# A decoder layer on one core: last softmax sums by TensorE, and statistics of three batches inside the units of the first attention

## The diff under test

The statistics of the first norm are taken tile by tile. Those of batches 0 and 1 come at the end of slots 14 to 17 and 22 to 25, one tile a slot; those of batch 2 at the end of slots 30 and 31, two tiles a slot. Variances, root and factors of all three batches are then made at once, in the drain; those of batch 3 come at the start of the second attention, with its statistics ahead of that loop. The factors of the first three batches and the even tiles of batch 0 come before VectorE's output additions of step (34, 1), and the two transposes of batch 0 move from step (34, 3) to (34, 2).

The sums of the last unit are no longer added up by GpSimd and split: TensorE multiplies all eight float32 blocks of exponentials with a float32 column of ones, 32 products of 128x128 with 128x1, and adds over the key blocks in `bank_a`. VectorE inverts them one step (slot 34, step 2) earlier in the program order than before (slot 35, step 0).

```diff
@@ -90,29 +90,32 @@
                                      for k, shape in (("mv", [P, n, 2]), ("st", [P, n, 6]), ("rs", [P, 4, n])))
         self.x = [x_acc[:, t * C:(t + 1) * C] for t in range(n)]
 
-    def statistics(self, dve, b):
-        sm, own = self.sm, range(b * NT, (b + 1) * NT)
-        for t in own:
-            dve.bn_stats(self.st[:, t, :], self.x[t]).then_inc(sm["stats"], 1)
-        for t in own:
-            dve.wait_ge(sm["stats"], t + 1)
-            dve.bn_aggr(self.mv[:, t, :], self.st[:, t, :]).then_inc(sm["aggr"], 1)
-        dve.wait_ge(sm["aggr"], b * NT + NT)
-        dve.tensor_scalar(self.rs[:, 0, b * NT:(b + 1) * NT], self.mv[:, b * NT:(b + 1) * NT, 1], EPS, None, ALU.add
-                          ).then_inc(sm["var"], 1)
-    def root(self, act, b):
-        own = slice(b * NT, (b + 1) * NT)
-        act.wait_ge(self.sm["var"], b + 1)
-        act.activation(self.rs[:, 1, own], self.rs[:, 0, own], ACT.Sqrt).then_inc(self.sm["root"], 1)
-    def factors(self, dve, b):
-        sm, own = self.sm, slice(b * NT, (b + 1) * NT)
-        dve.wait_ge(sm["root"], b + 1)
-        dve.reciprocal(self.rs[:, 2, own], self.rs[:, 1, own]).then_inc(sm["inv"], 1)
-        dve.wait_ge(sm["inv"], b + 1)
+    def statistics(self, dve, t):
+        dve.bn_stats(self.st[:, t, :], self.x[t]).then_inc(self.sm["stats"], 1)
+    def moments(self, dve, t):
+        dve.wait_ge(self.sm["stats"], t + 1)
+        dve.bn_aggr(self.mv[:, t, :], self.st[:, t, :]).then_inc(self.sm["aggr"], 1)
+    def variances(self, dve, b, count):
+        own = slice(b * NT, (b + count) * NT)
+        dve.wait_ge(self.sm["aggr"], (b + count) * NT)
+        dve.tensor_scalar(self.rs[:, 0, own], self.mv[:, own, 1], EPS, None, ALU.add).then_inc(self.sm["var"], count)
+    def root(self, act, b, count):
+        own = slice(b * NT, (b + count) * NT)
+        act.wait_ge(self.sm["var"], b + count)
+        act.activation(self.rs[:, 1, own], self.rs[:, 0, own], ACT.Sqrt).then_inc(self.sm["root"], count)
+    def factors(self, dve, b, count):
+        sm, own = self.sm, slice(b * NT, (b + count) * NT)
+        dve.wait_ge(sm["root"], b + count)
+        dve.reciprocal(self.rs[:, 2, own], self.rs[:, 1, own]).then_inc(sm["inv"], count)
+        dve.wait_ge(sm["inv"], b + count)
         dve.scalar_tensor_tensor(self.rs[:, 3, own], self.mv[:, own, 0], -1.0, self.rs[:, 2, own], ALU.mult, ALU.mult
-                                 ).then_inc(sm["shift"], 1)
+                                 ).then_inc(sm["shift"], count)
 
     def even(self, engine, b):
 
@@ -285,11 +288,18 @@
         def bridge_at(t, i):
-            return {(34, 3): (*TURN2, CONTEXT2), (35, 0): (SELF2,), (35, 1): (QUERIES2,), (35, 2): (KEYS2,)}.get((t, i), ())
+            return {(34, 2): TURN2, (34, 3): (CONTEXT2,), (35, 0): (SELF2,), (35, 1): (QUERIES2,), (35, 2): (KEYS2,)}.get((t, i), ())
             return {(0, 3): 1, (2, 0): 2, (3, 0): 3}.get((t, i))
+        def statistics_at(t, i):
+            b, n = divmod(t - 14, PAIRS)
+            if i < 3 or not 0 <= b < B - 1 or n >= (NT if b < 2 else NT // 2):
+                return ()
+            return (b * NT + n,) if b < 2 else (b * NT + 2 * n, b * NT + 2 * n + 1)
@@ -490,13 +500,24 @@
                 mm.then_inc(sm["pe_o"], 1)
+            def last_sums():
+                u = UNITS - 1
+                pe.wait_ge(sm["act_s"], 8 * UNITS)
+                pe.wait_ge(sm["act_rows"], 2 * UNITS)
+                pe.wait_ge(sm["ones"], 2)
+                for h in range(2):
+                    for qb in range(NT):
+                        for kb in range(NT):
+                            n = h * NT + qb
+                            mm = pe.matmul(bank_a[:, n:n + 1], pt[:, (8 * u + 2 * kb + h) % RING, qb * P:(qb + 1) * P], ones32[:, :],
+                                           start=kb == 0, stop=kb == NT - 1)
+                mm.then_inc(sm["pe_sum"], 1)
             def sums(u):
-                if u < UNITS - 1:
-                    pe.wait_ge(sm["pool_lo"], 2 * u + 2)
-                else:
-                    pe.wait_ge(sm["dve_lo"], 2)
+                pe.wait_ge(sm["pool_lo"], 2 * u + 2)
                 if u == 0:
-                    pe.wait_ge(sm["ones"], 1)
+                    pe.wait_ge(sm["ones"], 2)
                     turned.done(pe)
@@ -537,7 +558,7 @@
                     pe.wait_ge(sm["dve_b"], 8 * UNITS)
                 elif e == 2:
-                    pe.wait_ge(sm["act_rows"], 2 * UNITS)
+                    pe.wait_ge(sm["dve_r"], UNITS)
                 else:
@@ -582,7 +603,7 @@
                     if i == 0 and 0 <= t - 2 < UNITS:
                         rows(t - 2)
-                    if i == 0 and 0 <= t - 4 < UNITS:
+                    if i == 0 and 0 <= t - 4 < UNITS - 1:
                         sums(t - 4)
@@ -593,6 +614,8 @@
                     for e in bridge_at(t, i):
                         bridge(e)
+                    if (t, i) == (UNITS + 2, 2):
+                        last_sums()
@@ -719,7 +742,7 @@
                     for n in {(0, 3): (2, 3), (1, 1): (4, 5), (1, 2): (6, 7)}.get((t, i), ()):
                         split_w(n)
-                    if i == 2 and 0 <= t - 3 < UNITS:
+                    if i == 2 and 0 <= t - 3 < UNITS - 1:
                         high_sum(t - 3, 0)
@@ -733,7 +756,7 @@
                         split_w2(t // 10)
                     if (t, i) == (34, 0):
-                        norm.root(act, 0)
+                        norm.root(act, 0, B - 1)
                     if (t, i) == (34, 1):
@@ -763,10 +786,6 @@
                                              ).then_inc(second.sm["dve_self" if e == SELF2 else "dve_cross"], 1)
-            def low_sum(h):
-                dve.wait_ge(sm["act_ps"], 2 * UNITS - 1 + h)
-                dve.tensor_tensor(psh[h][:, 1, :], ps[h][:, :], psh[h][:, 0, :], ALU.subtract).then_inc(sm["dve_lo"], 1)
             def far_line(kb):
@@ -815,7 +834,8 @@
                 if u > 1:
                     dve.wait_ge(sm["act_x"], 4 * u - 4)
-                dve.reciprocal(r[u % 2][:, :, :].rearrange("p h t -> p (h t)"), bank_e[0][:, 0:2 * NT]).then_inc(sm["dve_r"], 1)
+                dve.reciprocal(r[u % 2][:, :, :].rearrange("p h t -> p (h t)"), (bank_a if u == UNITS - 1 else bank_e[0])[:, 0:2 * NT]
+                               ).then_inc(sm["dve_r"], 1)
@@ -836,6 +856,9 @@
                 for i in range(NT):
                     u = t - 2 if i > 0 else t - 3
+                    if (t, i) == (34, 1):
+                        norm.factors(dve, 0, B - 1)
+                        norm.even(dve, 0)
                     if i == 2 and 0 <= t - 3 < UNITS:
@@ -862,19 +885,22 @@
                         dve.wait_ge(sm["cst2"], 3 * DMA)
                         dve.tensor_scalar(second.bias[:, :], second.braw[:, :], WS, None, ALU.mult).then_inc(sm["bias"], 1)
-                    if (t, i) == (UNITS + 2, 2):
-                        low_sum(0)
-                        low_sum(1)
-                    if (t, i) == (33, 3):
-                        norm.statistics(dve, 0)
-                    if (t, i) == (34, 1):
-                        norm.factors(dve, 0)
-                        norm.even(dve, 0)
+                    for n in statistics_at(t, i):
+                        dve.wait_ge(sm["pool_x"], 4 * (n // NT * PAIRS + PAIRS - 1) + n % NT + 1)
+                        norm.statistics(dve, n)
+                        if n > 0:
+                            norm.moments(dve, n - 1)
+                    if (t, i) == (32, 3):
+                        norm.moments(dve, (B - 1) * NT - 1)
+                        norm.variances(dve, 0, B - 1)
                     for e in bridge_at(t, i):
                         bridge(e)
+                    if (t, i) == (UNITS + 2, 2):
+                        invert(UNITS - 1)
         def gpsimd(pool):
             pool.memset(ones[:, :], WS).then_inc(sm["ones"], 1)
+            pool.memset(ones32[:, :], WS).then_inc(sm["ones"], 1)
@@ -920,9 +946,9 @@
                     if 0 <= u < LAST:
                         add_out(u, (i + 3) % 4)
-                    if i == 3 and 0 <= t - 2 < UNITS:
+                    if i == 3 and 0 <= t - 2 < UNITS - 1:
                         add_exponentials(t - 2, 1)
-                    if i < 2 and 0 <= t - 3 < UNITS:
+                    if i < 2 and 0 <= t - 3 < UNITS - 1:
                         add_exponentials(t - 3, i + 2)
@@ -1574,10 +1600,10 @@
                 if 0 <= n - FILL < FILLS:
                     make(n - FILL)
+                if n - FILL == 1:
+                    norm.root(act, B - 1, 1)
                 if 0 < n - FILL < B:
-                    norm.root(act, n - FILL)
-                if 1 < n - FILL <= B:
-                    norm.odd(act, n - FILL - 1)
+                    norm.odd(act, n - FILL)
                 u, i = unit_at(n, ROWS_AT)
@@ -1636,6 +1662,11 @@
             dve.memset(bank_o[:, :], 0.0).then_inc(sm["cleared"], 1)
```

(15 more changed lines are left out.)

## What the kernel has to compute

```python
 def _L0_attn_ref(x, emb_weight, qkv_w, o_w):          # 16 heads of 64
        qkv = (x @ qkv_w.T).reshape(B, S, 3, N_HEAD, HEAD_DIM)
        q, k, v = (qkv[:, :, i].transpose(0, 2, 1, 3) for i in range(3))
        bias = emb_weight[_rel_buckets(S)].transpose(2, 0, 1)[None]
        attn = jax.nn.softmax(jnp.einsum('bhqd,bhkd->bhqk', q, k) * HEAD_DIM ** -0.5 + bias, axis=-1)
        a = jnp.einsum('bhqk,bhkd->bhqd', attn, v).transpose(0, 2, 1, 3).reshape(B, S, N_HEAD * HEAD_DIM)
        return a @ o_w.T
    x = _layernorm(x + _L0_attn_ref(x, ...), axis=-1)      # float32 [4, 512, 256]
    x = _layernorm(x + _L0_xattn_ref(x, ctx_512, ...), axis=-1)   # causal self + cross attention, 16 heads of 16
    x = _layernorm(x + _L0_ffn_ref(x, ...), axis=-1)       # 3 of 8 experts for each batch
    return x
```

## Baseline

| what | value |
|---|---|
| three runs | 1251.63 us median, 1248.38 to 1265.25 |
| profiled execution: time, span | 1253.7 us, 1251.9 us |
| mean granted clock of TensorE | 0.982 |
| TensorE matmul busy | 1166.5 us (93%) |
| VectorE busy | 919.2 us (73%) |
| ScalarE busy | 819.8 us (65%) |
| GpSimd busy | 530.4 us (42%) |
| chain that ended last | PE 79%, DVE 11%, issue 5%, ACT 4%, DMA 1% |

### One profiled run, no edit

How to read it: one execution, slowest core, us unless ns; L and a number is a source line. 1 busy time by engine, 2 the same in 40 slices (tenths; PEclk the granted TensorE clock), 3 DMA queues, 4 the chain that set the end, 5 groups by cost and what they waited for, 6 DMA issues and landing times.

```text
span 1251.9 us, 25141 instructions
## 1 busy us (share of the span) xinstructions
PE 1166.5 (93%) x8869; PEld 529.5 (42%) x8869; DVE 919.2 (73%) x2371; ACT 819.8 (65%) x1579; POOL 530.4 (42%) x533
## 2 busy tenths in 40 slices
PE   6699999999999999977899999999988899999998
PEld 2333434444444444324422323322333366666666
DVE  2577777777777777766888988878976668656564
ACT  3566666666666666643578787777766867666663
POOL 0987778888888888854211211121211140000000
PEclk9899999999999999987999999989999999999999
DMA  6634333433333322103122122112100531323200
GB/s 200 185 91 122 93 97 83 116 84 83 82 85 84 82 83 84 44 10 90 45 61 74 55 59 71 44 52 78 43 27 12 192 135 68 123 97 123 97 18 17
DMA packets 82482, 102.77 MB, mean 82 GB/s; under 512 B 12626, under 2 KB 74066, under 8 KB 82358
## 3 DMA queue, kind: packets, MB, share of 16 engines
q1 hardware_dynamic: 81174, 100.64, 27.2%
q10 hardware_dynamic: 160, 0.39, 0.1%
q0 software_dynamic: 1024, 0.13, 0.1%
HBM read 65.14 MB, written 10.68 MB: 61 GB/s over the span
## 4 chain that ended last, share of the span: by engine, by line
PE 79%; DVE 11%; issue 5%; ACT 4%; DMA 1%; POOL 0%; ACTq 0%; SPq 0%; DVEq 0%
PE a_s L1359 10%; PE a_o L489 9%; PE a_m L1345 7%; PE a_a L432 7%; PE a_o L1278 7%; DVE a_mx L1667 5%; PE a_s L479 5%; PE a_m L1233 5%; PE a_s L480 4%; PE a_a L442 3%; PE a_e L529 3%; PE a_s L1260 3%; PE a_a L166 3%; PE a_m L455 3%; PE a_s L1345 2%
## 5 line engine op out<-in xcount | busy, mean ns | idle before, releaser
L1667 DVE TENSOR_REDUCE a_mx<-a_m 128x1 f32<-128x512 f32 (+3 forms) x512 | 272.1, 583 | 48.6 <-PE a_m L1233 34.9
L1492 ACT ACTIVATE a_pt<-a_s 128x512 f32<-128x512 f32 (+3 forms) x512 | 235.8, 518 | 88.6 <-PE a_s L1260 87.2
L677 ACT ACTIVATE a_pt<-a_s 128x512 f32<-128x512 f32 x256 | 149.5, 597 | 166.1 <-DVE a_s L806 138.6
L797 DVE CUSTOM_DVE_ANT_0 a_junk<-a_m,a_rtile 128x512 f16<-128x512 f32 x256 | 167.2, 686 | 8.1 <-issue 8.1
L887 POOL TENSOR_TENSOR a_ps<-a_ps,a_pt 128x512 f32<-128x512 f32 x128 | 159.7, 1271 | 0.0
L489 PE MATMUL a_o<-a_pt,a_v 128*64 128x512 f32 x512 | 138.1, 617 | 2.6 <-DVE a_a L811 2.5
L1913 POOL TENSOR_SCALAR_AFFINE_SELECT a_pt<-a_pt 128x512 f32<-128x512 f32 x64 | 40.6, 634 | 205.3 <-ACT a_pt L1492 205.3
L806 DVE TENSOR_TENSOR a_s<-a_s,a_near 128x218 f32<-128x218 f32 (+1 forms) x256 | 107.8, 432 | 15.0 <-PE a_s L480 12.4
L786 DVE TENSOR_TENSOR a_nat<-a_a,a_nat 128x512 f16<-128x512 f32 x64 | 44.2, 691 | 89.7 <-ACT a_nat L649 89.7
L479 PE MATMUL a_s<-a_q,a_k 128*128 128x512 f16 x256 | 99.2, 387 | 6.4 <-issue 2.2
L899 POOL TENSOR_TENSOR x_acc<-x_acc,a_part 128x256 f32<-128x256 f32 x120 | 87.2, 727 | 31.7 <-DVE x_acc L828 31.1
(11 more groups left out here) (300 smaller groups left out, 2615.2 us busy)
## 6 DMA issues: line engine op xcount, KB each, us to landing
a_rtile<-lines SPq DMA_DIRECT2D x32, 448.0 KB, 3.9
a_q<-a_nat SPq DMA_DIRECT2D x192, 64.0 KB
a_k<-a_nat SPq DMA_DIRECT2D x192, 64.0 KB
a_vy<-in_Wa SPq DMA_DIRECT2D x12, 1024.0 KB, 4.9
a_vy<-in_Wb SPq DMA_DIRECT2D x12, 1024.0 KB, 7.2
a_qk<-halves SPq DMA_DIRECT2D x40, 128.0 KB, 2.7
halves<-a_held SPq DMA_DIRECT2D x16, 256.0 KB, 2.2
halves<-a_held SPq DMA_DIRECT2D x32, 128.0 KB, 2.4
```

What stands on the lines that cost most here:

```text
L677: act.activation(pt[:, n % RING, ::-1], bank_s[j % 2][:, :], ACT.Exp, scale=SC1 / QS).then_inc(sm["act_s"], 1)
L797: dve.tensor_tensor_reduce(junk[h][:, :], bank_m[h][:, :], rtile[:, u % 3, h, qb * P:qb * P + S], -1 / MAXROW, 3e38, ALU.add, ALU.min, mx[ ...
L1492: act.activation(pt[g % 4][:, h, first:], bank_s[(32 * u + j) % 3][:, first:], ACT.Exp, scale=SC2 / QS).then_inc(sm["act_s"], 1)
L1667: dve.tensor_reduce(mx[u % 2][:, qb, to:to + 1], bank_m[j % 3][:, 0:keys], AX.X, ALU.max).then_inc(sm["dve_b"], 1)
```

## Measured

The kernel now needs 0.95% more time.

The change made the kernel slower: 1263.04 us median (1258.35 to 1268.65) against 1249.84 us (1247.1 to 1265.25), a ratio of 1.0095 with a 95% interval of 1.0075 to 1.0115. The ratio stands for about 12 us; the two medians lie 13.2 us apart. The profiled execution took 1260.14 us with a span of 1258.4 us. The mean granted clock of TensorE went with it: 0.971 on average over the launches of the changed kernel, 0.979 over 57 launches of the kernel before that were timed beside the experiments.

The account below looks back on a forecast made before the run. It took the first attention's drain, a short serial chain between VectorE and TensorE, to bound the kernel where the change acts; 1.8 + 0.7 + 1 + 1.5 + 3 - 1 = 7 us off 1251.6 gives 1244.6 us, 8 in 10 between 1238 and 1251.

Parts of the forecast that it names:

- The float32 products: End of the drain: 32 products at 0.13 us each, 4.2 us, in idle time, replace the split sums; net gain 1 us.
- the rest of the span: Outside the drain's serial chain: set by TensorE and hardly changes; no size given.
- a gain of 1.5 us: Drain, five microseconds from 555 us: TensorE kept busy, so its clock should not fall to 0.50; 1.5 us gained.
- Statistics out of slot 33: Drain: four statistics, aggregates and variance leave slot 33, where TensorE then idles 1.83 us; 1.8 us gained.
- 1 us was charged: Inside the units: twelve added statistics, with aggregates about 5.3 us on VectorE, mostly vanish beside TensorE; 1 us lost.
- Transposes earlier: Drain: the norm of batch 0 is followed at once by its transposes; 0.7 us gained.
- Start of the second attention: Behind the barrier: VectorE's 6.0 us from statistics to maxima is halved, with three batches gone; 3 us gained.
- The strongest way to the other side: Drain and full units: products take two or three times the estimate, statistics delay bias additions by 5.3 us; about 1256 us.

## Review

### Why the prediction was wrong

The measured outcome is a kernel that is about 12 us slower (ratio 1.0095), where 7 us less were forecast. Two causes make it up: 32 float32 products that hold TensorE for 10.59 us and bring the barrier of all engines between the two attentions later, and a lower clock of TensorE that falls mostly behind that barrier. With the last unit's sums put back alone the kernel took 1257.6 us: of the loss 5.5 us went with them, and 7.2 us over the 1250.3 us of the old kernel stayed, although the barrier then came no later than before (517.1 us after the first exponential of the first attention, 516.8 before). So the part that does not need the products is the larger one.

**The float32 products were mis-sized, by a factor of 2.5.** The prediction took 32 products at the 0.13 us of a float32 transpose, 4.2 us, and held that they fit into time in which TensorE was idle, for a net gain of 1 us. The waits of TensorE that went away with the old sums were 2.38 and 1.30 us. Each product is two records, and each record loads 128x128 float32 weights for a single column: 64 records, 10.59 us in the changed kernel. At full clock 16 records took 1.84 us; at half clock 64 took 13.65 us. The 16 products of float16 halves that they replace took 0.55 us. They also stand in the queue ahead of the output products and projections, so VectorE waited 8.28 us for the last inverse. With a quarter of them left the barrier came 8.2 us earlier, with twice as many 13.5 us later, and with the products alone added to the kernel before it came 3.2 us later. Against the old sums in the otherwise changed kernel they brought the barrier 4.4 us later (521.5 against 517.1 us after the first exponential), where 1 us of gain was counted. This turned a lead of 2.9 us at the transposes into a barrier that is 2.8 us late. The Trainium skill, page "TensorE: Matmul & The Clock Gate", section "Weight-path perf modes — Fast Weight Load (FWL) and DoubleRow", says that weights 128 wide are loaded the fast way unless the input is float32; by that rule the trace agrees, with 16 float16 products in 0.55 us and 16 float32 records in 1.84 us.

**A lower clock in the rest of the program, which the prediction did not have among its terms.** It held that the rest of the span is set by TensorE and hardly changes, and counted the clock only inside the drain (the last slots ahead of the barrier, in which the last units finish), as a gain of 1.5 us, because TensorE would be kept busy. Both steps failed. Inside the drain the clock fell while TensorE did nothing but these products, recorded busy in every microsecond: it was 1.00 until 550 us and 0.50 from 551 us on, and stayed there for 10 us. (In the old kernel it was at 0.50 there for 7 us.) And over whole launches the mean clock fell from 0.979 to 0.971. At 0.90 us for each 0.001, the slope over 150 launches of ten kernels, that is about 7 us; at equal clock the changed kernel is about 4 us slower than before. The two make up the 12 us, within the fit's spread of 2.4 us, but they are not cleanly apart: of some 28 us more at half clock in the changed kernel's trace about 5 lie in the 30 us ahead of the barrier, where the products run, about 16 behind the barrier, and about 8 ahead of the first exponential, where the two kernels do nearly the same work.

The lower clock behind the barrier needs none of the changed work, as a plain wait shows: with only a memset of 2.62 us on VectorE put in front of the barrier of the old kernel, which delayed it by 1.8 us, the kernel took 1263.25 us against 1250.23 us, 13 us more, at a clock of 0.968 to 0.976 in all four launches; of the 13 launches of the old kernel beside it two were like that (1263 us at 0.967). With a memset of 1.34 us, a delay of 0.8 us, it took 1249.20 us and the clock stayed at 0.979 or more. And with the sums and the second attention's start as before, one execution ran within 0.4 us of the old one for 40 us behind the barrier, then had its clock fall twice where it had held, and was 4.2 us late 58 us behind the barrier. TensorE is busy there for 3.1 to 3.2 of 5 us, in the fast kernel as well. So the kernel before runs through thin stretches in which the clock can fall, and it mostly did not: 46 of its 57 launches have 0.978 or more, against 1 of 25 after the change. Which of the changed kernel's falls would have come without its own work was not separated. The long wait changed two things, when the second attention starts and how long TensorE stood idle before it (3.5 us before, 6.0 us with the memset), and it does not tell them apart. The longer idle time is not needed for the fall, though: TensorE stood idle there for 3.5 us in the changed kernel, with the sums put back, and with the second attention's start put back as well, and in all three traces the clock fell 40 to 45 us behind the barrier. A later barrier is not needed either: with a quarter of the products it came 3.5 us sooner than before, and the clock fell. What does decide on it stays open. The Trainium skill, page "TensorE: Matmul & The Clock Gate", section "What's actually happening", says that the hardware watches the engine's activity on a time of its own, which does not start with the kernel, so that the clock of one kernel changes at other points in other runs. By that rule the trace agrees: the old kernel's own launches spread from 0.967 to 0.984.

**The terms one by one.**
- Statistics out of slot 33, 1.8 us forecast: right in size. With them away from the last slots the last exponential comes 1.9 us sooner after that of the unit before. But the same statistics inside the units cost what they brought: the time from one unit's first exponential to the next is 15.52 us without one, 15.66 us with one (eight units) and 16.06 us with two (two units), 2.2 us in all, where 1 us was charged. With the sums put back, the distance from the first exponential to the barrier was 517.1 us, against 516.8 us before: the moved norm brings nothing up to the barrier.
- Transposes earlier, 0.7 us: they start 2.9 us earlier, but with the sums as before the barrier came 517.1 us after the first exponential, no sooner than the 516.8 us of the kernel before. The last work of VectorE ahead of the barrier is the last unit's output additions; the earlier transposes were not tried alone.
- Start of the second attention, 3 us, by taking three batches' statistics out of it: partly right. With the statistics moved the first maxima came 2.0 to 2.3 us sooner after the barrier. In each of the five traces with the new start, though, the clock fell some 40 us behind the barrier, and the lead was gone at the first exponentials.
- The strongest way to the other side, 1256 us, named the length of the products and the statistics inside the units. Both came true, the first at 2.5 times the estimate, the second with 2.2 us of the 5.3 us that it allowed for. It had no lower clock among its terms either, and stopped 7 us short of the 1263.0 us; the range ended at 1251 us all the same.

### What to carry to other kernels

A product of TensorE with one moving column cost its weight load here (the 64 records of the products took 10.59 us, their weight loads 10.62 us), and with float32 weights of 128x128 that is two records of 0.115 us at full clock; splitting the block into float16 halves before it is used as weights, as the old kernel does, made it 16 products in 0.55 us. Making the wide float32 block the moving operand was not tried. Where a gap of VectorE is filled by spreading its work over a pipeline, price the work again at its new place: 0.14 us for each of the spread statistics came back in the unit's period. Before a difference under 1% is put down to a change, look at the mean granted clock of every launch, and add a plain wait at the same place as a control.

### What was not expected of the hardware

- The granted clock fell to 0.50 under an unbroken row of one-column float32 products, with TensorE recorded busy for 1.00 of every microsecond. With twice as many products it stayed low for 24 us.
- A barrier 1.8 us later, by a memset and nothing else, cost 13 us at the median over four launches; one 0.8 us later cost nothing over ten.
- With the float32 sums alone changed, ten launches fell into two groups, 1250.9 to 1255.3 us at 0.978 to 0.980 and 1262.3 to 1269.0 us at 0.967 to 0.970.
